# A triangular inverse in blocks of 16 and a convolution that leaves its PSUM banks early, in the delta-rule phase of a four-phase kernel

## The edit

The inverse is computed in two diagonal blocks of 16, both in the same instructions (15 rows in place of 31), and the block beside them as two products of 16x16 blocks, of which VectorE does 10 of 16 rows with a product and a reduction each, and GpSimd the other 6 with a product and four adding steps each. ScalarE writes its share of the convolution to the SBUF tile `raw` and not back to the PSUM bank, and VectorE's three taps read and write `raw`. Projection and convolution of a unit now spread over two iterations. The chain of states uses all 16 slots, four for each chunk; every other step gets a new slot; the inverse is done by slot 10 and scaled at the end of the same iteration. Some tiles share memory, and SiLU of queries and keys is done apart from that of values, each with its own table loads.

```diff
-    SLOTS = 4 + 3 * CT
+    SLOTS = 4 * CT
     ORDER = (2, 3, 0, 1, 4, 5)
-    ROWS = C - 1
+    HC = C // 2
+    BY_POOL = 6
+    BY_DVE = HC - BY_POOL
...
+        def below_times_first(s, k0, k1, pr):
+            t_lane, n_lane, rows = t_lanes[s % 2], n_lanes[s % 2], slice(k0, k1)
+            pr = pr[:, :].rearrange("p (k m j) -> p k m j", k=k1 - k0, m=HC)
+            return (pr, free_bcast(t_lane[:, rows, 0:HC], 2, HC), free_bcast(n_lane[:, HC:C, 0:HC], 1, k1 - k0),
+                    x_lane[:, rows, :])
...
+                def solve_below(s, part):                      # GpSimd
...
+                    ch.step(nc.gpsimd.tensor_tensor(pr, left, right, ALU.mult))
+                    width = HC // 2
+                    while width:
+                        ch.wait()
+                        halves = pr[:, :, :, 0:width], pr[:, :, :, width:2 * width]
+                        to = halves[0] if width > 1 else out.unsqueeze(3)
+                        ch.step(nc.gpsimd.tensor_tensor(to, *halves, ALU.add))
+                        width //= 2
...
                     nc.scalar.copy(xpad[:, t, :, KC - 1:], bank[:, :].rearrange("c (p l) -> c p l", p=NP))
-                    nc.scalar.activation(bank[:, :], bank[:, :], ACT.Copy, scale=conv_w[:, t, KC - 1:KC]).then_inc(
-                        S["qkv_read"], 1)
+                    nc.scalar.activation(raw[:, t, :, :], bank[:, :].rearrange("c (p l) -> c p l", p=NP), ACT.Copy,
+                                         scale=conv_w[:, t, KC - 1:KC]).then_inc(S["qkv_read"], 1)
...
-                            out = bank if k < KC - 2 else raw[:, t, :, :]
-                            nc.vector.scalar_tensor_tensor(out, xpad[:, t, :, k:k + P], conv_w[:, t, k:k + 1], bank, ALU.mult,
-                                                           ALU.add).then_inc(S["conv_step" if k < KC - 2 else "conv_done"], 1)
+                            nc.vector.scalar_tensor_tensor(raw[:, t, :, :], xpad[:, t, :, k:k + P], conv_w[:, t, k:k + 1],
+                                                           raw[:, t, :, :], ALU.mult, ALU.add).then_inc(
+                                S["conv_step" if k < KC - 2 else "conv_done"], 1)
...
                 def solve_row(s, i):
...
-                    ch.step(nc.vector.tensor_tensor(pr, t_lane[:, 0:i, 0:i], free_bcast(n_lane[:, i, 0:i], 1, i), ALU.mult))
+                    pr, t_rows, n_row, column = block_row(s, i)
+                    ch.step(nc.vector.tensor_tensor(pr, t_rows, n_row, ALU.mult))
                     ch.wait()
-                    ch.step(nc.vector.tensor_reduce(t_lane[:, 0:i, i], pr, AX_X, ALU.add))
+                    ch.step(nc.vector.tensor_reduce(column, pr, AX_X, ALU.add))
...
                 def project(w, j):                             # TensorE
                     if j < 2:
                         pe.wait_ge(S["xt_ready"], KD * (w + 1))
                     else:
-                        pe.wait_ge(S["conv_done"], NT * f + j - 1)
+                        pe.wait_ge(S["qkv_read"], NT * w + j - 1)
...
-                        if chain is not None and m >= 4:
-                            k, phase = CT * chain + (m - 4) // 3, (m - 4) % 3
+                        if chain is not None:
+                            k, phase = CT * chain + m // 4, m % 4
...
-                        if m in (10, 12, 14):
-                            project(a, m - 10)
-                            project(a, m - 9)
+                            if m in (13, 14):
+                                project(a, m - 13)
+                            if m == 15:
+                                project(a, 2)
+                                project(a, 3)
```

More of the change, by code:

```diff
@@ L1143, in delta_phase @@
         v_feat = m_.sb("v_feat", P, KD, CT, P)
-        squares = m_.sb("squares", P, 2 * KD, L)
+        shared = m_.sb("squares_mask_gram", P, 2 * KD, L)
+        squares = shared
+        lam_mask, n_tok = (shared[:, 2 * i:2 * i + 2, :].rearrange("p t l -> p (t l)").rearrange(
+            "p (n h c) -> p n h c", n=CT, h=H) for i in range(2))
         st_sb = m_.sb("stat_rows", 64, L)
@@ L1205, in tokens_by_chunk, with diagonal_blocks, block_row, second_times_below @@
             return feat[:, t, :, :].rearrange("c n (p i) -> c p n i", p=NP)
+        def diagonal_blocks(lane, row, col, *dims):
+            whole = lane[:, :, :]
+            return bass.AP(whole.tensor, whole.offset + row * C + col,
+                           [list(whole.ap[0]), [HC * C + HC, 2]] + [list(d) for d in dims])
+        def block_row(s, i):
+            t_lane, n_lane = t_lanes[s % 2], n_lanes[s % 2]
+            pr = prod[:, 0:2 * i * i].rearrange("p (b k j) -> p b k j", b=2, j=i)
+            return (pr, diagonal_blocks(t_lane, 0, 0, (C, i), (1, i)), diagonal_blocks(n_lane, i, 0, (0, i), (1, i)),
+                    diagonal_blocks(t_lane, 0, i, (C, i)))
+        def below_times_first(s, k0, k1, pr):
[3 more added lines that the diff above has]
+                    x_lane[:, rows, :])
+        def second_times_below(s, k0, k1, pr):
+            t_lane, rows = t_lanes[s % 2], slice(k0, k1)
+            pr = pr[:, :].rearrange("p (k m j) -> p k m j", k=k1 - k0, m=HC)
+            return (pr, free_bcast(x_lane[:, rows, :], 2, HC),
+                    free_bcast(t_lane[:, HC:C, HC:C].rearrange("p j m -> p m j"), 1, k1 - k0), t_lane[:, rows, HC:C])
         def iterations(iteration):
@@ L1274, in iteration @@
                                 S[f"t_loaded{solve % 2}"], 16)
+                    if tail is not None:
+                        sp.wait_ge(S["out_added"], 2 * (tail + 1))
+                        for p in range(NP):
+                            sp.dma_start(unit_rows(x_out, tail, p), x_res[32 * p:32 * p + 32, :, :]).then_inc(
+                                S["x_stored"], 16)
+                    if conv is not None and conv + 1 < NU:
+                        load_x(conv + 1)
                 iterations(iteration)
@@ L1308, in iteration @@
                 def iteration(conv, front, solve, chain, tail):
                     f = front
[L1310 to L1357, removed]
@@ new lines, in iteration @@
+                    if solve is not None:
+                        solve_below(solve, 0)
+                    if conv:
+                        pool.wait_ge(S["conv_done"], NT * conv)
+                        edge = xpad[:, :, :, 0:KC - 1].rearrange("c t p k -> c (t p) k")
+                        if conv % TAU:
+                            nc.gpsimd.tensor_copy(edge, xpad[:, :, :, P:P + KC - 1].rearrange(
+                                "c t p k -> c (t p) k")).then_inc(S["carry"], 1)
+                        else:
+                            nc.gpsimd.memset(edge, 0.0).then_inc(S["carry"], 1)
@@ L1372, in iteration @@
                     for m in range(SLOTS):
-                        n = (m - 4) // 3
-                        if chain is not None and m >= 4 and (m - 4) % 3 == 1:
-                            act.wait_ge(S["u_psum"], CT * c + n + 1)
+                        if chain is not None and m % 4 == 1:
+                            act.wait_ge(S["u_psum"], CT * c + m // 4 + 1)
                             nc.scalar.copy(u[:, :], u_bank[:, 0:D]).then_inc(S["u_ready"], 1)
                         if front is not None and m == 0:
[L1378 to L1386, removed]
-                            ins.then_inc(S["v_feat"], 1)
-                            nc.scalar.preload_act_table_set("natural_log_exp_and_others")
@@ L1397, in iteration @@
-                        if conv is not None and m == 1:
-                            act.wait_ge(S["ln_mv"], CT * (a + 1))
-                            nc.scalar.activation(lnv[:, :], mv[:, :, 1], ACT.Ln, bias=eps[:, :]).then_inc(S["ln_var"], 1)
-                            act.wait_ge(S["ln_var"], a + 1)
-                            nc.scalar.activation(rstd[:, :], lnv[:, :], ACT.Exp, scale=-0.5).then_inc(S["ln_rstd"], 1)
-                        if tail is not None and m == 2:
+                            if tail:
+                                act.wait_ge(S["out_psum"], 2 * tail)
@@ L1403, in iteration @@
+                            nc.scalar.activation(o_sq, os[tail % 2][:, :, :], ACT.Square).then_inc(S["o_sq"], 1)
+                        if tail is not None and m == 3:
                             act.wait_ge(S["o_ms"], tail + 1)
@@ L1407, in iteration @@
                             nc.scalar.activation(o_r[:, :], o_ln[:, :], ACT.Exp, scale=-0.5).then_inc(S["o_r"], 1)
-                        if conv is not None and m == 3:
-                            act.wait_ge(S["ln_shift"], a + 1)
-                            for n_ in range(CT):
-                                ins = nc.scalar.activation(x[:, n_, :], x[:, n_, :], ACT.Identity, bias=nmr[:, n_:n_ + 1],
-                                                           scale=rstd[:, n_:n_ + 1])
-                            ins.then_inc(S["ln_done"], 1)
```

(117 more changed lines are left out.)

228 lines of the change are left out of this document (117 added, 111 removed).

## The computation

```python
q = silu(causal_depthwise_conv(x @ q_w, conv_q_w))      # k and v alike, 4 taps
...
attn = jnp.where(tri_strict, -(kb @ jnp.swapaxes(k, -1, -2)), 0.0)
for i in range(1, chunk):                               # (1 - attn)^-1, row by row
    row = attn[..., i, :]
    upd = jnp.einsum('bhnj,bhnjk->bhnk', row, attn)
    attn = attn.at[..., i, :].set(jnp.where(col < i, row + upd, row))
attn = attn + jnp.eye(chunk, dtype=attn.dtype)
u = attn @ v
w = attn @ kb
def step(S, inp):                                       # scan over the chunks
    qi, ki, ui, wi = inp
    attn_i = jnp.where(tri_incl, qi @ jnp.swapaxes(ki, -1, -2), 0.0)
    ui = ui - wi @ S
    oi = qi @ S + attn_i @ ui
    S = S + jnp.swapaxes(ki, -1, -2) @ ui
    return (S, oi)
...
o = g * o + (1.0 - g) * v_token
o = o * lax.rsqrt(jnp.mean(o * o, axis=-1, keepdims=True) + EPS) * o_norm_w
o = o.reshape(b, l, H * DV) @ o_w
```

## The kernel as it stood

| what | value |
| --- | --- |
| time, median of 3 runs | 2283.86 us (2281.27 to 2285.85) |
| the profiled execution | 2289.93 us, span 2288.2 us |
| busy, whole span: PE, DVE, ACT, POOL | 55%, 67%, 38%, 44% |
| delta phase, about | 1370 to 2050 us of the span |
| first and last start of GpSimd's `o_delta<-o_delta,v_gated`, one for each unit | 1547.4 and 2038.6 us |
| granted TensorE clock from 1633 to 1720 us | 0.73 |

### Its profile

How to read it: one execution, slowest core, us unless ns; L and a number is a source line. 1 busy time by engine, 2 the same in 40 slices (tenths; PEclk the granted TensorE clock), 3 DMA queues, 4 the chain that set the end, 5 groups by cost and what they waited for, 6 DMA issues and landing times. The chain is left out here.

```text
span 2288.2 us, 33451 instructions
## 1 busy us (share of the span) xinstructions
PE 1263.0 (55%) x13720; PEld 587.8 (26%) x13720; DVE 1540.0 (67%) x1990; ACT 859.0 (38%) x1570; POOL 1013.4 (44%) x467
## 2 busy tenths in 40 slices
PE   4365646565555556443665355565565565455745
PEld 1111212121212121111332222244243243342322
DVE  2598988888898989896611225777757868927112
ACT  3465554647464555532222043323413422012120
POOL 0688888797988788895110010012102112113110
PEclk8576867677767767665787776677777777667887
DMA  2917162543627171722899501221111211129897
GB/s 73 212 47 181 39 166 66 137 112 98 151 61 188 48 183 33 169 58 61 336 372 398 213 10 28 47 48 48 29 41 37 56 44 44 48 48 368 311 386 279
DMA packets 195626, 301.87 MB, mean 132 GB/s; under 512 B 84177, under 2 KB 126673, under 8 KB 179089
## 3 DMA queue, kind: packets, MB, share of 16 engines
q1 hardware_dynamic: 192240, 297.29, 43.9%
q0 software_dynamic: 2304, 2.37, 0.4%
q10 hardware_dynamic: 928, 0.07, 0.0%
HBM read 257.21 MB, written 42.47 MB: 131 GB/s over the span
## 5 line engine op out<-in xcount | busy, mean ns | idle before, releaser
L347 POOL TENSOR_TENSOR state<-dx_rep,b_rep 128x2048 f32<-128x2048 f32 x128 | 577.7, 4524 | 65.7 <-issue 48.5
L562 DVE TENSOR_TENSOR_SCAN psum<-psum,state 128x1024 f32<-128x1024 f32 x160 | 365.9, 2287 | 60.6 <-POOL state L347 38.1
L692 PE MATMUL psum<-state,sel 128*32 128x512 f32 x1024 | 192.1, 838 | 346.4 <-POOL state L354 337.8
L446 ACT ACTIVATE psum<-delta_rep,a_neg 128x511 f32<-128x511 f32 x512 | 331.2, 685 | 67.1 <-DVE state L562 66.9
L354 POOL TENSOR_TENSOR state<-state,c_rep 128x1024 f32<-128x1024 f32 x96 | 225.6, 2350 | 89.6 <-DVE state L562 89.6
L562 DVE TENSOR_TENSOR_SCAN state<-psum,state 128x1024 f32<-128x1024 f32 x96 | 218.8, 2279 | 18.3 <-ACT psum L446 18.3
L628 PE MATMUL psum<-xt,w_in 128*128 128x512 f32 x256 | 176.1, 852 | 59.0 <-DVE x_conv L531 37.1
L569 DVE TENSOR_TENSOR state<-psum,c_rep 128x1024 f32<-128x1024 f32 x160 | 195.9, 1224 | 5.5
L1314 POOL TENSOR_TENSOR o_delta<-o_delta,v_gated 128x1024 f32<-128x1024 f32 x8 | 18.8, 2350 | 374.3 <-DVE o_delta L1500 374.3
L1658 PE MATMUL psum<-xt_delta,w_qkv 128*128 128x512 f32 x192 | 132.6, 855 | 61.3 <-DVE conv_qkv L1468 58.7
L1483 DVE TENSOR_TENSOR prod<-t_lane,n_lane 128x1 f32<-128x1 f32 (+30 forms) x248 | 155.7, 628 | 5.5
(11 more groups left out here) (200 smaller groups left out, 2326.6 us busy)
## 6 DMA issues: line engine op xcount, KB each, us to landing
moe_w_set<-in_w SPq DMA_DIRECT2D x32, 4096.0 KB, 35.8
delta_rep<-delta_scratch SPq DMA_DIRECT2D x128, 256.0 KB, 4.5
dx_rep<-dx_scratch SPq DMA_DIRECT2D x128, 256.0 KB, 7.3
b_rep<-bc_scratch SPq DMA_DIRECT2D x32, 256.0 KB, 4.8
c_rep<-bc_scratch SPq DMA_DIRECT2D x32, 256.0 KB, 7.7
delta_scratch<-delta SPq DMA_DIRECT2D x32, 256.0 KB, 2.0
dx_scratch<-delta_x SPq DMA_DIRECT2D x32, 256.0 KB, 8.2
moe_x<-x_after SPq DMA_DIRECT2D x16, 512.0 KB, 10.9
```

Of the source, the lines that this page charges most:

```text
L347: nc.gpsimd.tensor_tensor(ring[q % RING][:, :, :], dx_rep[u % CHUNKS][:, :, :], free_bcast(b_rep[q // QPB % 2][:, g, :], 1, CB), ALU.mult) ...
L446: ins = nc.scalar.activation(dec[:, i, 1:], delta_rep[u % CHUNKS][:, c, 1:], ACT.Exp, scale=a_neg[:, dt * CB + c, g:g + 1])
L562: nc.vector.tensor_tensor_scan(bx if by_pool(k) else flat, flat, bx, 0.0, ALU.mult, ALU.add).then_inc(S["scan_done"], 1)
L692: ins = nc.tensor.matmul(bank[32 * c:32 * c + 32, :], sel[:, :], ring[q % RING][:, c, :], start=False, stop=(g == NG4 - 1), skip_group_che ...
```

## Expected

No engine is full; in-order engines wait for each other. Per full iteration 11 + 7 - 2 = 16 us less; 5 x 16 + 20 = 100 us, less some 6 for waits at new slots: 2190 us, between 2145 and 2245.

## Measured

New time over old: 0.9599, so faster.

The changed kernel takes 2192.53 us (median of 4 runs, 2187.78 to 2195.46), where the kernel before took 2282.68 in its runs beside it: a ratio of 0.9599, with a 95% interval from 0.958 to 0.9619, so faster by 4.0%. The medians differ by 90.2 us. The profiled execution spans 2185.9 us against 2288.2. Of these 102.3 us, 91.8 lie in the delta phase, counted from VectorE's first batch statistics (1313.31 before, so earlier than the 1370 given for it above, and 1308.29 after) to the last start of GpSimd's `o_delta<-o_delta,v_gated` (2038.63 and 1941.80). The rest, 5.0 us ahead of that stretch and 5.5 behind it, lies in phases that the change doesn't touch.

What follows compares the result with a forecast made beforehand.

Steps and rivals of the forecast that it cites:

- A full iteration would go from 87 to about 71 us: Per full iteration, 11 + 7 - 2 = 16 us less, about 71, which TensorE's 53 us plus its chain waits allow.
- Work of the inverse: On VectorE, the inverse would cost 23.7 us per unit in place of 35.1, so 11 us less.
- Contention with GpSimd, "up to 2 us": On VectorE, products that meet GpSimd's would stretch, adding up to 2 us.
- GpSimd's share of the inverse, "perhaps 18 us": On GpSimd, 5,952 elements would take 14 us, with ten short steps perhaps 18, in an engine busy 13 of 87.
- ScalarE's table loads: On ScalarE, two more table loads would be added, for which it has room.
- Bank waits, "most of 8.3 us": VectorE's waits for banks that ScalarE scales first, 8.3 us per unit; early release should give most back, counted as 7.
- Five full iterations at 16, and 5 to 10 us each from the first with an inverse and the last three: Over the iterations, 5 x 16 + 20 = 100 us less, minus some 6 for waits at the new slots.
- The strongest way to end slower: TensorE waits in new places in slots 9 to 15, GpSimd's products block VectorE's: iteration 3 us longer, 2305 us; slower: 0.06.

## Afterwards

### Why the prediction was right in its sum, and where its terms missed

The forecast was 2190 us between 2145 and 2245, and 2192.5 was measured. The main cause of the gain is the two parts that shorten waits and work: the early release of the convolution's PSUM banks, which ends TensorE's wait for VectorE's taps (26.8 us in four full iterations before, none with the release alone), and the inverse in blocks. Put into the kernel before without the new order, the release alone gave 2225.1 us against 2286.1, the blocks alone 2236.0 against 2288.5, and both together 2199.5 against 2286.1, a ratio of 0.9625 [0.9604, 0.9646] where the whole change has 0.9599 [0.958, 0.9619]. The new order of slots adds nothing that can be told from zero.

Below, an iteration is counted from one start of GpSimd's addition of `v_gated` to `o_delta` to the next. The lead is the four iterations ahead of the first start, then come four full ones, and the end is the three after them.

**A full iteration would go from 87 to about 71 us.** It did: the four that were measured went from 86.2 to 71.3 on average. (The 87 us came from a window inside an iteration of 92.4; the mean happens to be near it.) But the forecast got there with 11 us less work on VectorE, 7 of recovered bank waits and 2 of contention, which makes 9 us less busy time on VectorE and 7 less idle time; measured were 6.2 and 8.7. Two of the three terms were off, and the third was priced by another wait than the one that went.

- *Work of the inverse.* Forecast 23.7 us per unit in place of 35.1; measured 26.7. The 30 row instructions cost 9.8 where 10.8 were forecast; the four long ones 16.9 where 12.9 were. The whole excess is one product, of `x_lane` and a transposed reading of `t_lane`: 8.0 us for 2,560 elements, against 2.8 to 3.2 for its sister. Of the 26.7 us, 3.8 are waiting for GpSimd (next item); the 22.9 without them are near the forecast.
- *Contention with GpSimd, "up to 2 us".* Mis-sized. Of the 8.0 us, 4.6 are the product itself (4553 ns in the kernel with both parts in the old order, where GpSimd's own product doesn't meet it), and 3.4 are waiting. The taps take 885 ns in the new order and 746 with the release alone in the old one: 18 x 0.14 = 2.5 us more. With 0.4 for the first product that is some 6 us per unit. The forecast had asked which products meet GpSimd's, and had not seen that taps that no longer read PSUM would be among them. Where the taps meet GpSimd, it is for the most part not its share of the inverse but its addition to `o_delta`, which was there before: beside it six taps took 6.16 us, and six without it 4.05. Nor was the old inverse free of it: its products took 155.7 us in all and its reductions of the same sizes 125.2, 3.8 us per unit, and after the change the row products no longer show that (39.5 and 39.2). So the net increase is 2.5 us.
- *GpSimd's share of the inverse, "perhaps 18 us", and ScalarE's table loads.* GpSimd took 21.8 us per unit, 15.1 of them work (one unit in the kernel with the blocks alone, where VectorE isn't in its way), in an engine that is busy for 34.6 of 71.3 us. ScalarE became busy for 2.8 us more per full iteration, 28.7 of 71.3.
- *Bank waits, "most of 8.3 us".* The right size, taken from the wrong wait. The 8.3 us are VectorE's idle time ahead of its taps, 66.7 us over 8 units, and that lies mostly in the lead. VectorE's waits in the lead and in the four full iterations of the kernel before, then of the kernel with the release alone (us in total, times, longest):

```profile
DVE psum L1468 <- ACT psum L1367: 56.1, 19, 9.9
DVE psum L1468 <- ACT psum L1367: 10.5, 10, 2.1
```

```profile
DVE conv_qkv L1469 <- ACT conv_qkv L1369: 25.1, 8, 10.0
DVE conv_qkv L1469 <- ACT conv_qkv L1369: 7.1, 8, 1.5
```

In a full iteration it was 2.6 us, and 1.8 of that stayed. What the release removed there is TensorE's wait for the taps, 26.8 us in four iterations or 6.7 each, of which nothing is left with the release alone; the iterations then took 314.1 us in place of 344.8, 7.7 less each. The forecast had named that wait and not priced it, so that its 7 us fit is luck. With the blocks alone the four took 305.8 us, 9.8 less each. But both together in the old order gave 12.9 and not 17.4, where the forecast added the parts. Why they don't add up no run separates; TensorE's wait for ScalarE's squares, 44.6 us in those four iterations before, is one that neither part shortened (45.8 with both).

**Five full iterations at 16, and 5 to 10 us each from the first with an inverse and the last three.** This step failed in its places and held in its sum by luck: 94 us were forecast, and the medians differ by 90.2. The end, which the last three iterations fill, should have given 15 to 30 us and grew from 146.4 to 154.0, and it stayed at 146.3 with both parts in the old order, so it is the new order that costs it. The lead should have given 21 to 26 us (one of the five, and the first with an inverse) and shrank by 39.9, from 234.1 to 194.2 us. That is the release's: with it alone the lead took 197.2, and with the blocks alone 223.6. The forecast put the first two iterations at nothing, and they have a convolution each. With the release alone, counted between VectorE's batch statistics of one unit and the next, these two went from 37.4 and 58.2 us to 25.8 and 44.6, which is 25 of the 37 us. In the lead TensorE had waited 31.9 us for the taps and then waited none, and VectorE's 56.1 us became 25.1 (above). That the alternation of TensorE, ScalarE and VectorE over two banks is the path in these two iterations, with no chain beside it, is read from that and not tested apart.

**The strongest way to end slower**, TensorE waiting where it didn't, was real. The new order with neither other part took 2350.7 us against 2288.5. Per full iteration TensorE then waited 13.0 us for VectorE's taps at the statistics (11.2 before, for ScalarE's squares), 8.1 for them at the projections (6.7 before), and 11.2 at the transposes of the normalized rows for what VectorE adds to `x_res_delta` (0.9 before). In the whole change, its four full iterations:

```profile
PE psum L1746 <- ACT conv_qkv L1422: 31.9, 4, 8.6
PE psum L1825 <- DVE x_res_delta L1649: 31.8, 4, 8.1
```

The statistics wait 8.0 us for ScalarE alone, the transposes 8.0, and the projections no longer for the taps.

**A gain that the forecast did not see** is TensorE's clock at the projections. It is below.

What stays open: which of the steps moved by the new order lengthens the end. Its three iterations took 64.8, 54.8 and 34.5 us, against 59.7, 49.4 and 37.2 with both parts in the old order. The first now also holds two projections and 12 taps of the last unit; the second holds no tap, so these aren't all of it. The trace after shows TensorE idle for 8.84 us before a `y_chunk` there that stands behind the long product in VectorE's order, but the kernel before has longer waits of that kind (16.61 us) in its own end, and no run moved a single step. Nor did a run separate the new SiLU from the new order, or leave out GpSimd's share of the inverse. An estimate for that share, from the rows above: without waits VectorE's ten rows take 2.8 + 2.8 + 4.6 + 2.8 = 13.0 us, so the other six would take it 7.8, where its waits in the two products now cost 3.8.

### What to carry to other kernels

Ask of a PSUM bank that two or three engines pass on who has to let go of it last; one that ScalarE can empty into SBUF should not wait for VectorE's arithmetic. Here, with the release alone, 36.9 of some 61 us came from the pipeline's first four iterations, so look at its start as well as at its full iterations, and read a wait by stretches before it is averaged over all units. Two parts that each recover idle time of in-order engines needn't add up: here 7.7 and 9.8 us per iteration made 12.9. A new order of slots is best measured with and without its companions, since this one made the kernel 2.7% slower by itself and changed nothing that can be told from zero on top of the others.

### What the runs showed of the hardware

**A product of two SBUF operands on VectorE and one on GpSimd exclude each other.** VectorE and GpSimd after, in order of time (start, duration, engine):

```profile
1608.99 2.81 DVE L1554 TENSOR_TENSOR prod<-t_lane,n_lane 128x2560 f32<-128x2560 f32 x1
1611.84 2.82 DVE L1556 TENSOR_REDUCE x_lane<-prod 128x160 f32<-128x2560 f32 x1
...
1615.85 8.48 DVE L1554 TENSOR_TENSOR prod<-x_lane,t_lane 128x2560 f32<-128x2560 f32 x1
```

```profile
1609.03 6.10 POOL L1354 TENSOR_TENSOR prod_pool<-prod_pool 128x768 f32<-128x768 f32 x3
...
1615.72 4.19 POOL L1348 TENSOR_TENSOR prod_pool<-x_lane,t_lane 128x1536 f32<-128x1536 f32 x1
1619.99 7.64 POOL L1354 TENSOR_TENSOR prod_pool<-prod_pool 128x768 f32<-128x768 f32 x3
```

In the kernel with the blocks alone GpSimd's three additions meet no such product:

```profile
1636.50 3.45 POOL L1359 TENSOR_TENSOR prod_pool<-prod_pool 128x768 f32<-128x768 f32 x3
```

They take 3.45 us alone. Beside VectorE's first product, which starts 0.04 us ahead of them, they take 6.10, and 3.45 + 2.81 = 6.26. The second time GpSimd was first, by 0.13 us: its product ends at 1619.91, and VectorE's, "running" since 1615.85, ends at 1624.33, 4.42 us after that, about what it takes alone (4.6). Meanwhile GpSimd's next additions took 7.64, again longer by about VectorE's own time (3.45 + 4.42 = 7.87). The reduction with one SBUF operand takes 2.82 us beside GpSimd's work as elsewhere. So the recorded time of such an instruction includes its wait, and "busy" is not work. The taps are such instructions once they read SBUF alone: six of them beside GpSimd's addition to `o_delta`, and six with nothing of GpSimd's beside them.

```profile
1643.71 6.16 DVE L1529 SCALAR_TENSOR_TENSOR conv_qkv<-xpad_qkv,conv_w_qkv,conv_qkv 128x512 f32<-128x512 f32 x6
...
1663.81 4.05 DVE L1529 SCALAR_TENSOR_TENSOR conv_qkv<-xpad_qkv,conv_w_qkv,conv_qkv 128x512 f32<-128x512 f32 x6
```

```profile
1643.87 2.79 POOL L1362 TENSOR_TENSOR o_delta<-o_delta,v_gated 128x1024 f32<-128x1024 f32 x1 [6.33 <-DVE o_delta L1571]
```

The Trainium skill, page "SBUF — State Buffer", section "SBUF: two separate sides", calls this pair of ports an exclusive lock, held for a whole instruction by whichever starts first of a VectorE operation with two SBUF inputs and a GpSimd operation that reads SBUF; the trace agrees, with 6.10 us against 3.45 + 2.81.

**A transposed reading costs VectorE 1.6 times.** The same 2,560 products take 2.81 us with rows read in order and 4.55 us with the second operand at a step of 128 bytes, where GpSimd isn't in the way (8 instructions in the kernel with the blocks alone: 4544 ns the shortest, 4598 the median). On GpSimd the two products of 1,536 elements take 3.42 and 4.19 us. The Trainium skill, same page, section "Door 1: The DMA port swizzle", says that SBUF has lines of 16 bytes and that each step to a new line pays; the direction agrees with 2.81 against 4.55 us, and no run here tried a step in between.

**TensorE's clock fell after its waits for the taps.** One pair of tiles projected in the kernel before: the end of the matmuls of the pair ahead of it, TensorE idle for 4.3 us, then three windows of the projections' time.

```profile
1704.00:1705.30 1.30, 1.30 (x4) 0.32 (x2) 0.00 (x0) 0.71 (x2) 0.00 (x0) 1.00 0.00 0
1707.90:1712.20 4.30, 0.01 (x3) 0.00 (x0) 4.30 (x7) 0.00 (x0) 0.00 (x0) 0.80 0.00 0
1712.30:1714.30 2.00, 2.00 (x3) 0.97 (x4) 1.97 (x3) 0.00 (x0) 0.00 (x0) 0.50 0.03 8
1714.30:1716.30 2.00, 2.00 (x4) 0.84 (x3) 0.82 (x1) 0.22 (x1) 0.00 (x0) 0.50 0.16 66
1716.30:1718.40 2.10, 2.10 (x4) 0.53 (x3) 0.00 (x0) 0.93 (x2) 0.00 (x0) 0.75 0.46 187
```

The granted clock (the third number from the end) is 1.00 at the end of the pair ahead and 0.50 in the first two windows after it, the lower of the two levels, 1.2 GHz of 2.4; in the third it is 0.75. After the change, projections follow each other without that stop:

```profile
1632.40:1635.30 2.90, 2.90 (x15) 1.10 (x15) 0.00 (x0) 0.00 (x0) 0.00 (x0) 0.67 1.06 191
1636.50:1639.00 2.50, 2.50 (x13) 1.24 (x7) 1.60 (x3) 0.52 (x2) 1.05 (x1) 1.00 0.68 189
1639.00:1641.90 2.90, 2.90 (x11) 1.00 (x13) 2.17 (x4) 1.87 (x4) 0.00 (x0) 1.00 0.80 228
```

The first four of them, at 1632.40, still show 0.67: TensorE had been idle for 7.7 us until 1628.5, before the transposes ahead of them. Of all 192 projection matmuls the median went from 927 to 592 ns, before and after; with the release alone, in the old order, it is 592 too:

```profile
L1659 PE MATMUL psum<-xt_delta,w_qkv x192: 592/592/1222, 1315.7 to 1812.5; 128*128 128x512 f32 x192
```

It is 697 ns both with the blocks alone and with the new order alone. In the four full iterations all projections kept TensorE busy for 61.5 us before, 50.3 with the release alone and 47.5 after. So the release removed waits and also let the projections after them run at the higher clock; how much of the 61 us is the one and how much the other no run here separates. The clock granted over those four iterations as a whole is 0.75 before and after: what changed is which matmuls stand behind an idle stretch.
